# A macaron block on eight cores: the x stores one slot earlier, V's taps kept on chip, tokens loaded ahead of the x half, whose fold takes it by blocks of rows into six banks

**Trace summary.** The page is one execution under the profiler, slowest core; times in us unless marked ns, Lnnn a source line. Parts: engine busy times, 40 slices in busy tenths (PEclk is TensorE's granted clock), DMA queues, the critical chain, the costliest instruction groups (busy, mean ns, idle before and its releaser), DMA issues.

```text
span 3818.3 us, 45266 instructions; the slowest of 8 cores (3801.5 to 3818.3 us)
## 1 busy us (share of the span) xinstructions
PE 3748.5 (98%) x16960; PEld 3201.9 (84%) x16960; DVE 1529.3 (40%) x1958; ACT 556.7 (15%) x961; POOL 819.7 (21%) x637
## 2 busy tenths in 40 slices
PE   7999999989999899999999999999999999999999
PEld 5888888878888788888888888888888888888888
DVE  5323455424544245442374522442334422452222
ACT  1101121011210111100121200120111210111001
POOL 1444421321221122112202122212122220222222
PEclk9999999999999999999999999999999999999999
DMA  6444433473232723333267333334333433333332
GB/s 197 163 161 151 158 122 117 144 188 121 105 127 105 177 112 122 133 124 132 102 199 241 121 122 127 133 140 159 124 119 128 166 122 154 122 122 142 117 115 79
DMA packets 79542, 525.99 MB, mean 138 GB/s; under 512 B 7264, under 2 KB 12512, under 8 KB 39392
## 3 DMA queue, kind: packets, MB, share of 16 engines
q1 hardware_dynamic: 66880, 461.67, 33.8%
q0 software_dynamic: 3456, 44.04, 2.9%
q10 hardware_dynamic: 8992, 17.39, 2.0%
HBM read 451.77 MB, written 71.30 MB: 137 GB/s over the span
## 4 chain that ended last, share of the span: by engine, by line
PE 93%; DMA 3%; DVE 2%; issue 1%; DVEq 1%; POOL 0%; POOLq 0%; ACT 0%; ACTq 0%; SPq 0%
PE ps L514 89%; PE ps L481 2%; DMA pool<-w_sc 2%; DVE pool L823 2%; PE ps L493 1%; PE ps L589 1%; PE ps L577 0%; DVEq L822 0%; DMA pool<-wz_s 0%; PE ps L470 0%; DVE pool L831 0%; DMA pool<-vt_sc 0%; PE ps L471 0%; DMA pool<-pw_w 0%; DMA pool<-w1s 0%
## 5 line engine op out<-in xcount | busy, mean ns | idle before, releaser
L514 PE MATMUL ps<-pool 128*128 128x256 f32 (+3 forms) x16128 | 3550.6, 382 | 33.4 <-DMA pool<-w_sc 22.1
L514 PEld LDWEIGHTS ps<-pool 128*128 128x128 f32 x16128 | 3050.7, 189 | 532.5 <-issue 46.9
L823 DVE TENSOR_TENSOR pool<-ps,pool 128x512 f32<-128x512 f32 (+4 forms) x1036 | 733.1, 708 | 2076.8 <-PE ps L514 1971.5
L445 POOL TENSOR_TENSOR pool<-pool 128x512 f32<-128x512 f32 x152 | 195.2, 1284 | 2804.6 <-DMA pool<-w2s 2454.1
L823 DVE TENSOR_TENSOR pool<-pool 128x512 f32<-128x512 f32 (+5 forms) x724 | 649.2, 897 | 158.4 <-ACT pool L628 98.5
L628 ACT ACTIVATE pool<-pool,smalls_s 128x256 f32<-128x256 f32 (+6 forms) x528 | 292.1, 553 | 615.2 <-DVE pool L823 573.1
L628 ACT ACTIVATE pool<-ps 128x528 f32<-128x528 f32 (+5 forms) x112 | 64.4, 575 | 1307.1 <-PE ps L514 1089.9
L447 POOL TENSOR_TENSOR pool<-pool 128x512 f32<-128x512 f32 x152 | 201.4, 1325 | 118.8 <-issue 100.9
L448 POOL TENSOR_TENSOR pool<-pool 128x512 f32<-128x512 f32 x152 | 212.0, 1395 | 0.0
L450 POOL TENSOR_TENSOR pool<-pool 128x512 f32<-128x512 f32 x152 | 205.7, 1353 | 21.9 <-issue 0.4
L628 ACT ACTIVATE pool<-pool 128x512 f32<-128x512 f32 (+2 forms) x144 | 92.1, 639 | 622.5 <-DVE pool L823 502.4
(11 more groups left out here) (30 smaller groups left out, 152.5 us busy)
## 6 DMA issues: line engine op xcount, KB each, us to landing
pool<-w_sc SPq DMA_DIRECT2D x136, 1792.0 KB, 11.1
pool<-w2s SPq DMA_DIRECT2D x128, 1024.0 KB, 7.0
w_sc<-pool POOLq DMA_DIRECT2D x24, 1792.0 KB, 8.5
pool<-w1s SPq DMA_DIRECT2D x16, 1024.0 KB, 10.2
pool<-x_sc SPq DMA_DIRECT2D x4, 2048.0 KB, 13.3
pool<-gate_sc ACTq DMA_DIRECT2D x16, 512.0 KB, 10.0
out_fm<-pool SPq DMA_DIRECT2D x32, 256.0 KB, 8.5
pool<-T_fm SPq DMA_DIRECT2D x3, 2112.0 KB, 17.6
```

Of the source, the lines that this page charges most:

```text
L445: e.tensor_tensor(out=a(S1), in0=a(A21), in1=a(A22), op=ALU.add)
L514: mm = e.matmul(PS[:, BANK[p] + i, :n], pv(O_W + (2 * (s % 2) + i) * WS + which + k * 128, 128), moving(kind, q, operand, k, n), start=p i ...
L823: return e.tensor_tensor(out=out, in0=a, in1=b, op=op)
```

**Starting point.**

| | before |
|---|---|
| time, median of 3 runs | 3830.03 us (3821.79 to 4506.89) |
| the profiled execution's own time | 3819.82 us |
| its span, slowest core | 3818.3 us (the cores: 3801.5 to 3818.3) |
| TensorE busy | 3748.5 us, 98% |
| VectorE busy | 1529.3 us, 40% |
| ScalarE busy | 556.7 us, 15% |
| GpSimd busy | 819.7 us, 21% |
| chain that ended last | PE 93%, DMA 3%, DVE 2%, issue 1%, DVEq 1% |
| moved by DMA | 525.99 MB, mean 138 GB/s |

**Computes.**

```python
x = x + 0.5 * ffn(layernorm(x), w1, b1, w2, b2)      # h = gelu(x @ w1 + b1), 1024 -> 4096 -> 1024
t = layernorm(x)
tn = t / rms(t) * norm_scale
xh, z = split(tn @ in_w.T + in_b)                    # the x half and the gates' half of in_w
xc = depthwise_conv3(xh, dw_w) + dw_b                # three taps along the tokens
x_conv = xc @ pw_w.T + pw_b
y = ssm_forward(x_conv) + ssm_backward(x_conv)       # u = x_conv @ win (64 states), scan, @ wout
x = x + t + (y * sigmoid(z)) @ out_w.T + out_b
x = x + 0.5 * ffn(layernorm(x), w1, b1, w2, b2)
```

**Patch.** The order of the sync engine's loads changes, the x stores are issued in slot 7 and not in slot 8, and the next tokens' load in slot 8 and not in slot 9. The three tap matrices of V are loaded once, into places of their own, and the matrix of wout once in place of the first; before, they were loaded for each V tile into two buffers in turn. In the fold of the x half, six of eight output blocks accumulate side by side in six banks, so that it goes through the x half by blocks of rows, each waited for by itself; two output blocks follow. ScalarE does the first statistics before the copies of the fold, GpSimd starts behind the first sums, and the first group's combined operands are made in another order.

```diff
+O_TAP = (O_SIDE, O_SIDE + 1024, O_GT)
...
@@ sync engine
             for k in range(DC):
                 e.dma_start(out=pv(P_PW + k * 1024, 1024), in_=ap_pw[k * 128:(k + 1) * 128, :]).then_inc(pw_in[k], 16)
+            load(0, ap_in)
             for k in range(DC):
-                e.dma_start(out=pv(P_INX + k * 1024, 1024), in_=ap_inx[k * 128:(k + 1) * 128, :]).then_inc(inx_in, 16)
-            load(0, ap_in)
+                e.dma_start(out=pv(P_INX + k * 1024, 1024), in_=ap_inx[k * 128:(k + 1) * 128, :]).then_inc(inx_in[k], 16)
             load_pair("up", 0, 0)
...
             e.wait_ge(con_ev, 1)
             load_pair("up", 0, 1)
             load(1, ap_in)
+            for j in range(3):
+                e.dma_start(out=pv(O_TAP[j], 1024), in_=ap_vsc[j]).then_inc(taps_in, 16)
             for q in range(NQ):
                 for t in range(16):
...
-                    if t == 5 and 0 < q < NP:
-                        load_side("vt", q - 1, 0)
-                        load_side("vt", q - 1, 1)
-                    if t == 6 and 0 < q < NP:
-                        load_side("vt", q - 1, 2)
                     for i in range(2):
                         if z_in(q, t) is not None:
                             load_pair("z", z_in(q, t), i)
                         if ow_in(q, t) is not None:
                             load_pair("ow", ow_in(q, t), i)
+                    if t == 7 and 0 < q < NP:
+                        store_x2(q - 1)
                     if t == 8 and 0 < q < NP:
-                            store_x2(q - 1)
-                    if t == 9 and 0 < q < NP:
+
                         e.wait_ge(x_out, 16 * DC * q)
                         load(q + 1, ap_in if q + 1 < NP else ap_xsc)
-                    if q in (NP, NP + 1) and t == WOUT_SLOTS[0]:
-                        load_side("woc", q + 2, 0)
                 if q == NP - 1:
                     load_pair("z", q - 1, 0)
                     load_pair("z", q - 1, 1)
-                    load_side("vt", q, 0)
-                    load_side("vt", q, 1)
                     load_pair("z", q, 0)
-                    load_side("vt", q, 2)
                     load_pair("z", q, 1)
-                    load_side("woc", NP, 0)
+                    e.wait_ge(vtap_mm, 3 * NP)
+                    e.dma_start(out=pv(O_TAP[0], 1024), in_=ap_csc).then_inc(woc_back, 16)
                     store_x2(q)
...
@@ GpSimd, ahead of the combined weights
             e.memset(ONESD[:, :], 1.0 / D).then_inc(ones, 1)
+
+            e.wait_ge(sq_sum, DC)
             for f, s in enumerate(MADE):
...
@@ TensorE
             def v_tile(g):
                 b, n = aux_bank["v", g], half(g)
+                e.wait_ge(taps_in, 48)
                 for j in range(3):
-                    w = side()
+                    w = O_TAP[j]
...
                     if p == 1:
                         e.wait_ge(lnx_ok, DC * (q + 1))
                     elif p == 6:
-                        e.wait_ge(lnt_ok, 8 * (q + 1))
+                        e.wait_ge(lnt_ok, 8 * q + (8 if q else 4))
+                    elif p == 7 and q == 0:
+                        e.wait_ge(lnt_ok, 8)
...
-            e.wait_ge(fold_ev, DC)
-            e.wait_ge(inx_in, 16 * DC)
-            for d in range(DC):
-                if d == 4:
+            e.wait_ge(wt_ev, DC)
+            for k in range(DC):
+                e.wait_ge(fold_ev, k + 1)
+                e.wait_ge(inx_in[k], 16)
+                for d in range(6):
+                    mm = e.matmul(PS[:, d, :384], pv(P_INX + k * 1024 + d * 128, 128), pv(P_WJ + k * 384, 384),
+                                  start=k == 0, stop=k == DC - 1, skip_group_check=True)
+                if k == 5:
                     aux(("mean", 0))
+                if k == 6:
                     aux(("msq", 0))
-                if d >= 4:
-                    e.wait_ge(vt_ev, d - 3)
+            mm.then_inc(fold_mm, 1)
+            e.wait_ge(var_ev, 1)
+            for d in (6, 7):
                 for k in range(DC):
-                    mm = e.matmul(PS[:, d % 4, :384], pv(P_INX + k * 1024 + d * 128, 128), pv(P_WJ + k * 384, 384),
+                    mm = e.matmul(PS[:, d, :384], pv(P_INX + k * 1024 + d * 128, 128), pv(P_WJ + k * 384, 384),
                                   start=k == 0, stop=k == DC - 1)
                 mm.then_inc(fold_mm, 1)
-            e.wait_ge(var_ev, 1)
+            e.wait_ge(vt_ev, 6)
             e.wait_ge(prm_v, 3)
...
@@ ScalarE
             for d in range(DC):
                 act(pv(P_WT + d * 128, 128), PS[:, d, :128], AF.Copy).then_inc(wt_ev, 1)
+            squares(0, range(DC))
+            mean_out(0)
+            root1(0)
             for d in range(DC):
-                if d == 1:
-                    squares(0, range(DC))
-                e.wait_ge(fold_mm, d + 2)
-                act(pv(P_VT + d * 384, 384), PS[:, d % 4, :384], AF.Copy).then_inc(vt_ev, 1)
-                if d == 3:
-                    mean_out(0)
-                if d == 5:
-                    root1(0)
+                e.wait_ge(fold_mm, max(2, d - 3))
+                act(pv(P_VT + d * 384, 384), PS[:, d, :384], AF.Copy).then_inc(vt_ev, 1)
...
@@ VectorE
-            combine_ln(0, 0)
-            combine_ln(0, 2)
-            e.wait_ge(fold_mm, 10)
+            for which in (0, 1), (2, 3):
+                combine_ln(0, 0, which)
+                combine_ln(0, 2, which)
+            e.wait_ge(fold_mm, 5)
             ts(sc(SCON, 2), PS[:, 5, :2], 1.0, 0.0, ALU.mult, ALU.add).then_inc(con_ev, 1)
```

More of the change, by code:

```diff
@@ L1 @@
-import itertools
 import numpy as np
@@ L184, in build_nc @@
         sem = lambda n: es.enter_context(nc.semaphore(n))
-        small_in, win_in, inx_in, ones = sem("small_in"), sem("win_in"), sem("inx_in"), sem("ones")
-        pw_in = [sem("pw_in%d" % k) for k in range(DC)]
+        small_in, win_in, ones = sem("small_in"), sem("win_in"), sem("ones")
+        pw_in, inx_in = [sem("pw_in%d" % k) for k in range(DC)], [sem("inx_in%d" % k) for k in range(DC)]
         x_in = [sem("x_in0"), sem("x_in1")]
@@ L189, in build_nc @@
         w_out = [sem("w_out%d" % i) for i in range(4)]
-        side_in = [sem("side_in0"), sem("side_in1")]
+        taps_in, woc_back = sem("taps_in"), sem("woc_back")
         prm_a, prm_v = sem("prm_a"), sem("prm_v")
@@ L274, in build_nc @@
         for what in order:
-            b = {("msq", 0): 4, ("wout", NP, 1): 0, ("wout", NP, 2): 4, ("wout", NP, 3): 2}.get(what, 6)
+            b = {("wout", NP, 1): 0, ("wout", NP, 2): 4, ("wout", NP, 3): 2}.get(what, 6)
             aux_bank[what] = b
@@ L280, in build_nc @@
         yg_count = {what[1:]: n + 1 for n, what in enumerate(w for w in order if w[0] == "wout")}
[L283 to L295, removed]
         def banks_of_pair(e, b, kind, q, i):
@@ L325, in _ @@
         def _(e):
-            side_of = {b: n for n, b in enumerate(side_blocks)}
             def load(q, src):
@@ L350, in load_pair @@
                         e.dma_start(out=pv(O_W + n * WS, WS), in_=ap_wsc[number, p]).then_inc(w_in[n], 16)
[L352 to L357, removed]
             def store_x2(g):
@@ L458, in _ @@
         def _(e):
[L459 to L464, removed]
             def stat(what, i):
@@ L483, in v_tile @@
                     mm.then_inc(vtap_mm, 1)
-            woc = {}
             def wout_tile(q, m):
-                b, n, of = aux_bank["wout", q, m], 2 * half(q), max(q, NP + 1)
-                if of not in woc:
-                    woc[of] = side()
+                b, n = aux_bank["wout", q, m], 2 * half(q)
+                e.wait_ge(woc_back, 16)
                 e.wait_ge(scanned, 2)
                 for h in range(2):
-                    mm = e.matmul(PS[:, b + h, :n], pv(woc[of] + (2 * m + h) * 128, 128),
+                    mm = e.matmul(PS[:, b + h, :n], pv(O_TAP[0] + (2 * m + h) * 128, 128),
                                   pv(O_DATA + 1 + GROUPS[q][0], n), start=True, stop=True)
@@ L500, in aux @@
                         read_out(e, aux_before[what])
-                elif what != ("msq", 0):
+                else:
                     banks_of_pair(e, aux_bank[what], "z", NP - 1, 1)
@@ L894, in combine, with combine_ln @@
                     tt(t(j), x, y, ALU.subtract).then_inc(done, 1)
-            def combine_ln(q, f):
+            def combine_ln(q, f, which=(0, 1, 2, 3)):
                 n = half(q)
                 combine(lambda k, h: tiles(O_LNX, 4 * k + f, 2, h, n), lambda j: blocks(O_LNT, HW, 4 * j + f, 2, 0, n),
-                        (0, 1, 2, 3), lnt_ok)
+                        which, lnt_ok)
             def combine_h(q, f, which):
```

**After the run.** Run time stayed within half a per cent, down by 0.36%.

| | before | with the change |
|---|---|---|
| median of all runs | 3830.03 us (7 runs) | 3810.02 us (7 runs) |
| ratio, 95% interval | | 0.9964 (0.9951 to 0.9978) |
| mean span of a core | 3808.0 us | 3799.7 us |

The change takes 0.36% off, 13.8 us of 3830, where 38 us were forecast. In many executions some cores ran at a lower granted clock, in the profiled one of the change cores 4 to 7, so that cores 0 to 3 are read here, and each kernel is also told by its mean span, over all cores of dies whose cores all were above a clock of 0.991 (184 spans before, 44 of the change, whose standard deviation is 4.8 us). The four cores read of the change had spans of 3796.9 to 3804.3 us, against 3801.5 to 3815.4 us before.

A forecast was written before the change was run, and what follows sets the result against it. TensorE was taken to bound the kernel, busy 98% of the span; 15 (start) + 19 (weights) + 4 (taps) = 38 us of its idle time would go, from 3819.8 to 3830 us down to 3787 us, range 3773 to 3808 us.

The forecast's parts named there:

- nothing added on TensorE: Whole kernel: the change removes 38 us of TensorE's idle time and adds no work or waits there.
- the start: Before the first product: fold and statistics begin earlier, first product near 81 us instead of 96.17 us, gain about 15 us.
- The weights' waits in groups 1 and 2: Slot after the gates: x stored one slot earlier removes 19 of 22.1 us that TensorE waits for weights.
- way to slower: Slots 8 and 9: loads behind x stores and next tokens take some 35 us, waits grow 40 us, time near 3850 us.
- so they move with it: Second pair's weights, at the start: they hang on the constants ending that chain, so come earlier with it; no separate size.
- The taps: V's last tile in groups 1 and 2: all of its 4.2 us wait for taps goes.
- a risk for the third pair: At the start: the tap loads delay the third pair, part of the way to slower; no separate size.

**Why the prediction was wrong.**

The direction was right and the size was not: 38 us were forecast, 13.8 us came. The main cause is a wait that the change itself brought in. The x stores, put into slot 7, stand in group 3 ahead of slot 8's weights in one queue, and wait there for VectorE; TensorE then waits 10.7 to 12.3 us for those weights. With group 3's stores alone put back, the mean span of a core fell from 3799.7 to 3785.7 us. So the step that failed first is the sum's "nothing added on TensorE". The second cause is the new tap loads: with them moved behind slot 5 of the first group the mean span fell to 3791.7 us, and with both together to 3775.3 us, the slowest core to 3781 to 3783 us, 4 to 6 us below the 3787 us forecast. So these two places are worth as much as the whole of the missing gain. That the sum comes out then is partly luck, as the start stayed short of its term and a gain that the sum doesn't have, TensorE's clock, made up for it (both below). Step by step, on cores 0 to 3:

**The weights' waits in groups 1 and 2 (forecast: 19 of 22.1 us gone).** The mechanism was right: on the four cores those waits, 18.1 to 21.9 us in total, went fully, and with the stores back in slots 8 and 9 they were there again, 10.5 to 20.1 us. The step that failed is that only groups 1 and 2 were counted. There the gates' pairs stand in slot 7, whose last load goes out when the slot's pair is nearly done and VectorE with its residual. Group 3 has no gates' pairs in slot 7, so its stores come to the head of the queue before their x is made: issuing eight of them took 60.11 us, and slot 8's weights went out at 1674.11 us rather than 1652.50 us. The prediction's way to slower did put the stores ahead of slot 8's weights, but priced it by the time that the loads take to land, in every group; it was the queue's order, once.

**Slot 7 of group 1 (not in the sum).** With x stores beside GpSimd's store of the gates' weights, TensorE waits 3.2 to 4.2 us for GpSimd there; with the stores back in slot 8 it waited 0 to 1.1 us.

**The clock (not in the sum).** Behind a wait TensorE's products run for a stretch at the lower granted clock: behind the wait in group 3 on core 2, seven of them in 3 us at 0.50 (1.2 GHz), where later 15 took that time at 1.00. On the mean of the four cores, 25.0 us of products ran at 0.50 before, 23.4 us with the change and 10.2 us with the group-3 stores put back and the taps later as well. As half of such time is lost, that kernel won some 7 us so against the kernel before, an estimate, and the change alone under 1 us.

**The start (forecast: 15 us).** The first product came 9.0 us earlier on core 2 (93.86 to 84.83 us), and 7.1 to 10.1 us on the four cores, not 15. These are core 2's rows before, and those after for the statistics and the 24 normalizing steps:

```profile
36.87 23.16 PE L589 MATMUL ps<-pool 128*128 128x384 f32 x64 [9.70 <-DVE pool L827]
64.16 0.69 PE L470 MATMUL ps<-pool,ones_d 128*128 128x265 f32 x2 [4.13 <-DVE pool L823]
93.86 31.84 PE L514 MATMUL ps<-pool 128*128 128x265 f32 x128 [1.87 <-DVE pool L823]
...
58.81 0.61 PE L436 MATMUL ps<-pool,ones_d 128*128 128x265 f32 x2
63.58 0.61 PE L436 MATMUL ps<-pool,ones_d 128*128 128x265 f32 x2
71.95 19.05 DVE L793 TENSOR_TENSOR pool<-pool 128x530 f32<-128x530 f32 x24 [2.21 <-ACT pool L601]
```

Of the 15.7 us that TensorE stood idle there before (9.70, 4.13 and 1.87 us), nearly all had to go for the forecast; 6.1 us stayed, 3.56 us ahead of the fold and 2.54 us ahead of the first product. Two steps failed. The prediction had the fold begin right behind its first tap block; TensorE first waited 3.6 to 5.7 us for the first rows of the x half, which the tokens now precede. Without that cause it would still have waited: with the tokens behind the x half again it waited 3.3 to 3.4 us for ScalarE's eight copies of the products before, which the prediction didn't count, and the first product came at 85.61 us on core 2. So loading the tokens first neither gave nor cost anything that can be read. The other step took the two statistics for one. The prediction put them 5 us earlier and the start of the 24 steps at 67 to 68 us. The first did come 5.4 us earlier on core 2 (64.16 to 58.81 us), though VectorE's sums were ready at 50.25 us: it stands behind six blocks of rows of the new fold. Another block of rows (4.03 us) stands between it and the second, which came at 63.58 us, and the 24 steps began at 71.95 us. As TensorE itself was busy with the fold and the constants until 82.30 us, this second step cost 2.5 us at most. What is left to have shortened the start is that GpSimd no longer works beside VectorE's sums, and the new order of ScalarE and of the fold; how the 9 us divide among these was not tried. The 14 sum steps took 17.43 us on core 2 before, and this after:

```profile
39.22 11.03 DVE L793 TENSOR_TENSOR pool<-pool 128x530 f32<-128x530 f32 x14
```

The Trainium skill says of this (SBUF — State Buffer, "SBUF: two separate sides") that VectorE and GpSimd share one pair of ports, which one instruction holds alone while the other engine blocks, and that a VectorE instruction with two inputs in SBUF takes it against a GpSimd instruction that reads SBUF. This case's traces agree in direction: 17.43 us beside GpSimd, 11.03 us without.

**The second pair ("so they move with it").** This step failed: the second pair's weights do go out earlier with the constants (91.33 us on core 2, against 100.36 us), but GpSimd, which combines them, stood still for 10.77 us between two steps behind its own store, against 6.34 us before, and the second pair waited 5.0 to 7.5 us for it where it had waited 0 to 2.0 us. The pause is the time until that store has landed: 12.5 us on core 2 with the change, 8.5 us with the taps later and 6.0 us with tokens and taps later, and each time the drain instruction that GpSimd has there ended 0.1 us behind the landing. The tap loads, 1.5 MB right behind the weights and the tokens, are what lengthened it: the pause was 4.3 us with neither tokens nor taps in the queue, 6.8 to 8.6 us with the tokens, 10.8 to 13.5 us with both. The tap loads were counted as a risk for the third pair only. The Trainium skill says (DMA: Bandwidth & Descriptors, "Issuing engines are not separate DMA queues") that transfers issued by the scalar, sync and GpSimd engines run on the same 16 DMA engines and interleave; the three levels agree with that.

**The taps (forecast: 4 us).** Right: the wait of 1.9 to 4.9 us is gone on the four cores. On two of them TensorE waits 2.0 and 2.4 us for GpSimd in the out-projection, where it did not before; the cause of that was not tried.

**What to carry to other kernels.**

A queue is read one item at a time: before a store goes ahead of a load, ask of every group, the first and the last above all, whether the store's data are made by the time it comes to the head, for a store that waits holds back everything behind it. Where a long chain of transfers, combining and stores feeds the next stage, moving its start earlier moves its end only if nothing new shares its transfers: put loads that are needed late where no other engine waits on its own traffic. And a load moved ahead of another is paid for by that other; write both landings into the sum. A wait of TensorE also costs what the products behind it lose at a lower clock, here some 2.6 us behind a wait of 11.6 us, an estimate.

**What the runs showed of the hardware.**

- GpSimd's pause behind its own store of 1792 KB is not a constant: 4.3 us with nothing else in the sync engine's queue, up to 13.5 us with 3.6 MB there. The drain instruction behind the store ended 0.1 us after the store had landed. The profile puts the pause down to "issue", not to a DMA; the store's own time to landing (6.0 and 12.5 us on core 2) gives it away.
- The same eight stores of x took 60.11 us to issue where they waited for VectorE and 7.08 us (at 723.99 us, group 1, the same core) where VectorE was nearly done with them: the length of an issue in the queue's timeline shows the wait at once.
- After 12.25 us without a product, TensorE began at a granted clock of 0.50 and was at 1.00 later: 7 products in the 3 us from 1690.5 us, 15 in the 3 us from 1694 us. So this wait cost more than its length.
